# A two-layer graph kernel: the five engines' work lists reordered

**Profiler page.** How to read it: one execution, slowest core, us unless ns; L and a number is a source line. 1 busy time by engine, 2 the same in 40 slices (tenths; PEclk the granted TensorE clock), 3 DMA queues, 4 the chain that set the end, 5 groups by cost and what they waited for, 6 DMA issues and landing times. The chain is left out here.

```text
span 603.9 us, 13657 instructions
## 1 busy us (share of the span) xinstructions
PE 494.3 (82%) x3652; PEld 374.1 (62%) x3700; DVE 478.2 (79%) x1595; ACT 442.3 (73%) x1557; POOL 303.0 (50%) x884
## 2 busy tenths in 40 slices
PE   0662989989898988989898988989898988988882
PEld 0442667666666766676666766676666766665662
DVE  2557587888889888888889888888889888886644
ACT  2344887868778887868778887868778886868661
POOL 0364547556463746556463746556363746544202
PEclk9999999999999999999999999999999999999997
DMA  6111011111111011111111011111111011000000
GB/s 150 35 36 44 28 53 37 54 54 54 54 45 43 20 54 53 54 54 55 53 53 37 20 53 54 54 53 53 53 48 36 27 54 53 18 20 19 19 19 35
DMA packets 15404, 27.26 MB, mean 45 GB/s; under 512 B 2096, under 2 KB 2864, under 8 KB 15328
## 3 DMA queue, kind: packets, MB, share of 16 engines
q1 hardware_dynamic: 10720, 18.00, 9.6%
q10 hardware_dynamic: 4608, 8.39, 4.3%
HBM read 17.99 MB, written 4.19 MB: 37 GB/s over the span
## 5 line engine op out<-in xcount | busy, mean ns | idle before, releaser
L1411 PE MATMUL bank<-sj,tb 128*128 128x128 bf16 (+1 forms) x384 | 97.1, 299 | 0.8
L1423 PE MATMUL bank<-w2c,ht 128*128 128x128 f32 x640 | 92.7, 288 | 0.0
L1410 PE MATMUL bank<-si,tb 128*128 128x128 bf16 (+1 forms) x368 | 91.0, 296 | 0.9
L1423 PEld LDWEIGHTS bank<-w2c,ht 128*128 128x128 f32 x640 | 77.4, 191 | 18.3 <-issue 18.3
L693 ACT ACTIVATE sq<-bank 128x128 f32<-128x128 f32 x320 | 83.7, 281 | 4.2 <-PE bank L1423 2.8
L693 ACT ACTIVATION_READ_ACCUMULATOR sq<-bank 128x1 f32 x320 | 68.3, 213 | 0.0
L1088 DVE TENSOR_TENSOR sit<-bank,rstd 128x512 f32<-128x512 bf16 x80 | 55.0, 688 | 16.5 <-issue 9.1
L1434 PE MATMUL bank<-z,sit 128*128 128x128 f32 x512 | 67.6, 275 | 0.0
L1434 PEld LDWEIGHTS bank<-z,sit 128*128 128x128 f32 x512 | 62.3, 192 | 0.0
L340 POOL TENSOR_TENSOR w<-w,adjt 128x512 f32<-128x512 f32 x16 | 20.6, 1285 | 80.9 <-ACT w L604 80.9
L675 ACT ACTIVATE ht<-bank,b1c 128x512 f32<-128x512 f32 x80 | 55.9, 698 | 5.2 <-PE bank L1411 5.2
(11 more groups left out here) (215 smaller groups left out, 1340.9 us busy)
## 6 DMA issues: line engine op xcount, KB each, us to landing
xts<-x_t SPq DMA_DIRECT2D x16, 256.0 KB, 3.1
x_all<-x_n SPq DMA_DIRECT2D x16, 256.0 KB, 3.4
adjt<-adj_t SPq DMA_DIRECT2D x16, 256.0 KB, 2.7
adjs<-adj_n SPq DMA_DIRECT2D x16, 256.0 KB, 2.7
x_all<-x1s ACTq DMA_DIRECT2D x16, 256.0 KB, 2.7
out<-fo ACTq DMA_DIRECT2D x16, 256.0 KB, 2.4
ch<-c_fp SPq DMA_DIRECT2D x1, 416.0 KB, 4.0
cf<-c_f SPq DMA_DIRECT2D x1, 192.0 KB, 2.3
```

Source lines behind the costliest of these rows:

```text
L1410: mm(h_ps[:, cols_], tb[:, u, n, 0:128], si[:, s, cols_], start=(n == 0), stop=False)
L1411: last = mm(h_ps[:, cols_], tb[:, u, n, 128:256], sj[:, s, cols_], start=False, stop=(n == PARTS - 1))
L1423: last = mm(y_ps[:, cut(n)], ht[:, cut(n)], w2c[:, :], start=False, stop=(n == CH - 1))
```

**Starting point.**

- time, median of 3 runs: 606.11 us (605.8 to 606.88)
- profiled execution: 605.71 us, its span 603.9 us
- mean granted clock of TensorE: 0.993
- TensorE matmul busy: 494.3 us, 82%
- VectorE busy: 478.2 us, 79%
- ScalarE busy: 442.3 us, 73%
- GpSimd busy: 303.0 us, 50%
- TensorE busy from 200.00 to 400 us: 88%

**Task.**

```python
x_t = logmap0(x, C)
att = sigmoid(left[:, :, None] + right[:, None, :] + att_b) * adj
x_local = logmap(x[:, :, None, :], x[:, None, :, :], C)
x = layernorm(x + expmap(x, einsum('bij,bijd->bid', att, x_local), C))
h = relu(hi[:, :, None, :] + hj[:, None, :, :] + b1)   # hi = x @ W1[:H], hj = x @ W1[H:]
y = layernorm(einsum('bijk,kl->bijl', h, W2) + b2) * gamma + beta
x = layernorm(x + einsum('bij,bijh->bih', adj, y))
```

**Patch.** Each engine's `body` calls the same functions in another order. TensorE's body has five letters in place of four (lag 4 in place of 3), SyncE's has two; on VectorE and ScalarE the turn begins at another point of the cycle, so that many calls have a later letter without being later relative to the other engines. No function's contents, wait or buffer changes. ScalarE, VectorE and TensorE, cut to the lines around the tiles and the tables:

```diff
 # ScalarE
-                    squares(d, 4)
-                    keep_y(d, 4)
-                    inv_std(d, 4)
...
+                if d is not None:
+                    relu(d, 4)
+                if c is not None:
+                    distance(c, 2)
...
+                    distance(c, 3)
+                if b is not None:
+                    l0_w0(b)
+                if a is not None:
+                    l0_sqx(a)
+                if d is not None:
                     squares(d, 4)
+                if b is not None:
+                    l0_at2(b)
+                if c is not None:
+                    l0_x1t(c)
+                if b is not None:
+                    l0_at(b)
+                if d is not None:
+                    inv_std(d, 4)
                     keep_y(d, 4)
...
                 if c is not None:
                     split0(c, 0)
-                if b is not None:
-                    l0_at2(b)
-                if e is not None:
-                    store(e)
-                if c is not None:
                     split0(c, 1)
                     split1(c, 0)
                     split1(c, 1)
-                if a is not None:
-                    l0_sqx(a)
-                if c is not None:
-                    distance(c, 2)
+                    distance(c, 4)
                 if a is not None:
                     l0_norm(a)
                 if c is not None:
                     relu(c, 0)
                 if a is not None:
                     l0_atanh(a)
-                if c is not None:
-                    distance(c, 3)
-                    distance(c, 4)
+                if b is not None:
+                    l0_sqm(b)
+                if c is not None:
                     squares(c, 0)
-                if b is not None:
-                    l0_sqm(b)
-                if c is not None:
                     keep_y(c, 0)
                     relu(c, 1)
 # VectorE
...
+                if c is not None:
+                    row_hot(c, 2)
+                if b is not None:
                     exponent(b)
+                if c is not None:
+                    norm0_b(c)
+                if b is not None:
+                    clip_u(b)
                 if d is not None:
                     row_hot_t(d, 3)
+                if a is not None:
+                    x_sq(a)
...
                 if c is not None:
+                    col_hot(c, 1)
                     split2(c, 0)
                 if d is not None:
                     gamma_out(d, 3)
                 if c is not None:
                     split2(c, 1)
                 if a is not None:
-                    x_sq(a)
                     reciprocals(a)
 # TensorE
...
+                if b is not None:
+                    spread_logits(b)
+                if d is not None:
                     add_rows(d, 1)
                     second(d, 3)
                     turn_hot(d, 2)
                     gather(d, 4)
                     add_rows(d, 2)
+                if a is not None:
+                    logits_raw(a)
+                if d is not None:
+                    turn_hot(d, 3)
+                if c is not None:
+                    row_ranks(c, 0)
+                if d is not None:
                     second(d, 4)
-                if c is not None:
-                    row_ranks(c, 0)
-                if d is not None:
-                    turn_hot(d, 3)
```

More of the change, by code:

```diff
@@ L299, in load_adjt, with body @@
                 sp.dma_start(adjt[:, :], grp(adj_t, g)).then_inc(sem["adjt_loaded"], 16)
-            def body(a):
+            def body(a, b):
+                if b is not None:
+                    load_x(b)
+                    load_adjt(b)
                 if a is not None:
-                    load_x(a)
-                    load_adjt(a)
                     load_adj(a)
-            run_groups(sp, body, 0)
+            run_groups(sp, body, 1)
             def dense():
@@ L487, in body @@
             def body(a, b, c, d):
+                if c is not None:
+                    rows_2(c)
+                    rows_3(c)
+                    rows_4(c)
+                    h_part(c)
                 if b is not None:
+                    hold(b)
+                    keep_x2(b)
                     weights_1(b)
@@ L499, in body @@
                     cols_1(a)
+                if d is not None:
+                    finish_3(d)
+                if a is not None:
                     cols_2(a)
                     split_rows(a)
-                if d is not None:
-                    finish_3(d)
                 if b is not None:
                     rows_1(b)
-                    rows_2(b)
-                    rows_3(b)
-                    rows_4(b)
-                if a is not None:
-                    keep_x2(a)
-                if b is not None:
-                    h_part(b)
-                if a is not None:
-                    hold(a)
             run_groups(pool, body, 3)
@@ L716, in body @@
                 if b is not None:
-                    l0_u(b)
+                    l0_esig(b)
+                    l0_logs(b)
+                if d is not None:
+                    keep_x1(d)
+                if b is not None:
+                    l0_lnd(b)
+                if d is not None:
+                    squares(d, 3)
+                if b is not None:
+                    l0_lse(b)
+                if e is not None:
+                    finish(e)
+                if d is not None:
+                    relu(d, 4)
+                if c is not None:
+                    distance(c, 2)
                 if d is not None:
                     inv_std(d, 3)
-                    squares(d, 4)
-                    keep_y(d, 4)
-                    inv_std(d, 4)
+                    keep_y(d, 3)
+                if c is not None:
+                    l0_rs(c)
+                if b is not None:
+                    l0_u(b)
+                if c is not None:
+                    distance(c, 3)
                 if b is not None:
                     l0_w0(b)
+                if a is not None:
+                    l0_sqx(a)
+                if d is not None:
+                    squares(d, 4)
+                if b is not None:
+                    l0_at2(b)
                 if c is not None:
@@ L728, in body @@
                     l0_at(b)
+                if d is not None:
+                    inv_std(d, 4)
+                    keep_y(d, 4)
                 if c is not None:
                     split0(c, 0)
-                if b is not None:
-                    l0_at2(b)
-                if e is not None:
-                    store(e)
-                if c is not None:
                     split0(c, 1)
@@ L748, in body @@
                     l0_atanh(a)
-                if c is not None:
-                    distance(c, 3)
-                    distance(c, 4)
-                    squares(c, 0)
                 if b is not None:
@@ L755, in body @@
                 if c is not None:
+                    squares(c, 0)
                     keep_y(c, 0)
@@ L759, in body @@
                     l0_m(b)
-                if a is not None:
-                    l0_rows(a)
                 if c is not None:
@@ L765, in body @@
                     distance(b, 0)
+                if e is not None:
+                    store(e)
                 if a is not None:
-                    l0_bc(a)
+                    l0_rows(a)
                 if c is not None:
+                    squares(c, 1)
                     keep_y(c, 1)
-                    squares(c, 1)
                 if b is not None:
@@ L777, in body @@
                 if c is not None:
-                    keep_x1(c)
                     inv_std(c, 1)
+                if b is not None:
+                    distance(b, 1)
                 if a is not None:
-                    l0_logs(a)
-                    l0_esig(a)
+                    l0_bc(a)
                 if c is not None:
@@ L786, in body @@
                     relu(c, 3)
-                if b is not None:
-                    distance(b, 1)
-                if c is not None:
                     inv_std(c, 2)
[L791 to L795, removed]
-                if c is not None:
[L797 to L801, removed]
             run_groups(act, body, 4)
@@ L1121, in body @@
                 if b is not None:
+                    ranks_b(b)
+                if d is not None:
+                    col_hot(d, 2)
+                if c is not None:
+                    dot_m(c)
+                    sum_xm(c)
+                if b is not None:
+                    mask_ranks(b)
+                if d is not None:
+                    row_hot_t(d, 0)
+                    col_hot(d, 3)
+                if e is not None:
+                    finish_a(e)
+                if c is not None:
+                    clip_uq(c)
+                if b is not None:
+                    bad(b)
+                if c is not None:
```

(97 more changed lines are left out.)

**Outcome.** The kernel now needs 2.4% more time.

The changed kernel took 620.44 us (median of 6 runs, 619.24 to 622.29), the kernel before 605.95 us beside it (6 runs): a ratio of 1.0243, 95% interval 1.0221 to 1.0266, 14.5 us slower. In the profiled execution, 620.55 us, the span was 618.2 us, 14.3 more than before.

The account below looks back on a forecast made before the run. The turn was taken as TensorE's work plus about 4 us of waiting. About 1.0 us gained, perhaps part of another 0.5, less 0.3, gave net 0.9 us a turn, about 14 us in 16 turns: 606 - 14 = 592 us, range 579 to 607.

Parts of the forecast that it names:

- No engine is saturated: Steady turn of about 33.3 us: TensorE works 29.32, VectorE 28.86, ScalarE 27.23; call order can touch only TensorE's 4 us waiting.
- the waits that were named: TensorE's `second` waiting for `ht`, four a turn of 0.51 us, and `rest1` waiting for the first split, 1.03 a turn.
- the wait before the tables: On TensorE, `rest1` waiting for the first split: 6.2 us in six turns, 1.03 a turn.
- The two calls ahead of `relu` of tile 1: ScalarE's two `distance` calls, 0.72 us each, said to delay `relu`; `distance` 2 and 3 were to move to an earlier stretch.
- about 1.2 us a turn gained by waits that go: Two `ht` waits caused by ScalarE's order go, about 1.0 us a turn; part of another 0.5 us may be hidden.
- I let this cost 0.3 us a turn: Allowance for ScalarE's copy of tile 4 before `split0` and VectorE's `row_hot` and `exponent` before the norm: 0.3 us a turn.
- The way to the other side: Serial chain from norm to splits sets the turn; `ht` waits move to `rest1`, 0.607 us lands whole: 616 us; slower 0.22.
- Filling and draining: The kernel's start and end, claimed to stay alike, since most new lags only cut the cycle elsewhere.

**Why the prediction was wrong.**

The forecast was 592 us, about 0.9 us a turn gained; the kernel became 14.5 us slower, 1.1 us a turn.

**The main cause.** VectorE does `exponent` ahead of the norm that makes `x1s`, the output of layer 0, and ScalarE does `w0`, which reads the exponent, ahead of its squares of tile 4. Together these start the work of GpSimd that follows earlier, its first multiplication 0.3 us behind the start of `x1s` in place of 3.1, and it then runs at the same time as `x1s` and as the end of the output norm: 2.18 us in place of 1.11 for the one, 1.24 in place of 0.16 for the other's last Newton step. That holds VectorE for 2.15 us a turn, and TensorE waits for it, 1.4 us for `x1s` and 1.0 us for the `osb` behind the Newton step. With `exponent` alone moved behind the norm both instructions were short again, the turn at full clock went from 34.80 to 34.02 us, and the kernel from 620.44 to 608.44 us, 12.0 of the 14.5 us. That move takes away both the 0.69 us of `exponent` and the overlaps. How the 12 us divide between them was not settled in full. What was measured: in the kernel before, the norm put behind `exponent`, without an overlap on `x1s`, left the turn at 33.89 us, where it had been 33.91; in the changed kernel, `w0` moved behind the squares of tile 4 made `x1s` short but put the overlaps onto other instructions of VectorE, and gave back 5.7 us, with a turn of 34.63 us at full clock.

**What held.** No engine is saturated, and the waits that were named did go: 2.05 us a turn of TensorE waiting for `ht` shrank to one wait of 0.4 us, ScalarE's 2.03 us for `x_sq` vanished, and the wait before the tables fell from 1.0 to about 0.3 us a turn. (The two calls ahead of `relu` of tile 1 were `distance` 3 and 4, not 2 and 3; the fourth went ahead of `relu` of tile 0.) From `x1t`, ScalarE's copy of the transposed `x1s`, to the next `relu` of tile 4 the turn did get shorter, 28.76 to 27.46 us, and 26.04 without the overlaps.

**The step that failed** is the sum: about 1.2 us a turn gained by waits that go, less "I let this cost 0.3 us a turn" for ScalarE's copy and for `row_hot` and `exponent` ahead of the norm. Both sides were wrong.

The cost: `exponent` ahead of the norm by itself made the turn at full clock 0.78 us longer, and with that the whole kernel 12.0 us. `row_hot` was not what cost: with the norm ahead of both the kernel took 610.14 us, no less than with `exponent` alone moved. What the 0.3 us left out was GpSimd. It is busy half of the time and bounds nothing, and the forecast gave it no term; by when it ran it held VectorE for 2.15 us a turn, where before it had held the final output for 1.1.

The gain: with `exponent` moved back and both overlaps gone the turn is 34.02 us, against 33.98 before, so that nothing is left of the 1.2 us. The forecast followed the calls out of the stretch that waited and did not follow them to where they went. `distance` 2 and 3, `sqx` and one of the logarithms, 0.71 + 0.71 + 0.61 + 0.72 = 2.75 us of ScalarE, now stand between `relu` of tile 4 and `x1t`; only `keep_y` and `inv_std` of tile 4, 0.58 and about 0.5 us, left it. That part of the turn grew from 5.27 to 7.34 us, and to 7.98 with `exponent` moved back, while the other fell from 28.76 to 26.04: what the one gave, the other took. The waits came back between the same two engines as well: ScalarE now waits 2 us a turn at `relu` for TensorE's `gather`. That these four calls are the reason is argued and not shown: no run moved them alone, and of the 7.98 us, 1.44 are `w0` waiting for the `exponent` behind the norm.

**The way to the other side** that was named, 616 us, had the right chain, from the norm over `turn_x1` to the tables, but another link: ScalarE's copy of tile 4, 0.607 us. No run moved that copy. That its 616 us lies near the 620.44 measured is luck, as far as the runs show. Room was overlooked in the same way: before, `x1s` could be 0.6 us later for nothing; after, the 0.69 us of `exponent` with 1.07 us of overlap were too much.

**The granted clock**, not in the forecast, fell to 0.50 in nine places ahead of the drain, and the mean was 0.950. It is a consequence more than a cause: with matmuls put into two of TensorE's gaps the clock stayed at 0.995 and the kernel took 618.92 us, 1.5 us less.

**Filling and draining** came out alike in sum, as forecast: 3.6 us later at the second group, 3.5 us won back at the end. With `exponent` moved back the kernel is still 2.5 us above the one before; in its profiled execution the second group's `turn_x1` came 2.9 us later than before, the 13 turns lost 1.8 us, in four of which the clock fell, and the end won back 2.0. What delays the first groups was not tried.

**What to carry to other kernels.**

When only the order changes, cut the turn at a few events and add up both sides: a call taken out of one stretch stands in another, and the gain is the difference. Then look at which engines will newly run at the same time, the idle one too. Here a subtraction on GpSimd, harmless in itself, held a four-column instruction of VectorE for 1.1 us because the order let them meet. The sign to look for is an instruction that takes much longer in one place of the turn than in another.

**What the runs showed of the hardware.**

Some VectorE instructions are held until an overlapping GpSimd `tensor_tensor` ends. This struck `x1s` (a `tensor_scalar` of 128 columns, 0.34 us alone, up to 1.405 us), a `tensor_scalar` of four columns (0.17 us alone, 1.18 us) and a `scalar_tensor_tensor` of four columns (0.16 us alone, 1.24 and 1.13 us), all of which read SBUF only. It did not strike all: in the changed kernel VectorE's `tensor_scalar` that writes `tb` and its `tensor_tensor` that writes `sit`, which read PSUM, ran through such overlaps and took at most 0.02 us longer. In the other sense GpSimd's `dl` took 1.37 us in place of 1.27 when it began while `fo` was still being written. The Trainium skill, page "SBUF — State Buffer", section "Who interferes with whom", says that VectorE and GpSimd share a pair of ports that one instruction takes whole, the first to issue, and that `tensor_scalar` in a two-port mode and instructions with two SBUF inputs need it. The traces agree as to which instructions are held; which of two issued first they do not tell, since the long one of `x1s` is recorded as starting about 0.05 us ahead of the multiplication that it outlasts. They add that the length of the VectorE instruction does not matter: four columns wait as long as 128.

A mean clock of 0.950 over 618 us is 31 us of full clock missing, yet giving nearly all of it back brought 1.5 us. In the turns from 200 to 400 us in which the clock was down at `turn_x1`, TensorE waited there 0.4 us or not at all, in place of 1.44 us: the slower matmuls used up time in which it would have waited.
